# Decoder of six layers on 8 cores: one shared schedule of steps against a list of finer steps for each engine

### What does this kernel compute?

```python
# layer 0
x = ln(x + attn(x))            # 16 heads of 16, causal softmax
x = ln(x + xattn(x, ctx))      # 32 heads of 8, axial rope on q and k, softmax over 128 context tokens
x = ln(x + moe_ffn(x))         # 256 -> 1024 -> 256 gelu, top-2 of 8 low-rank experts (R = 8)
# layer 1
x = ln(x + latent_attn(x))     # 16 heads, q rank 128, kv rank 64, shared rope key, causal softmax
x = ln(x + xattn(x, ctx))      # as above
x = ln(x + bit_ffn(x))         # gate/value/out with 8-bit rows and ternary weights, silu gate

def xattn(x, ctx):
    q = rope((x @ Wq).reshape(b, n, 32, 8)); k, v = split(ctx @ Wkv); k = rope(k)
    w = softmax(einsum('bqhd,bkhd->bhqk', q, k) * scale)
    return einsum('bhqk,bkhd->bqhd', w, v).reshape(b, n, 256) @ Wout + bout
```

### What was edited?

Each engine gets a list of its own, in which a token is the unit's letter (a, b: self; c, d: cross; e, f: lora; g, h: latent; i, j: cross; k, l: bit; the first letter of a pair is sequence 0) and the step. Steps are cut finer: PT into two halves of 2 heads each (on TensorE and ScalarE), the masked keys of POOL into single blocks of 4 heads, the reciprocal and the product of the normalisation into two steps, the aggregation and the variance into two steps. In the routing steps `ru` of the lora stage the last wait of a part stands at the start of the next. A step name without a part on that engine does nothing there. Buffers, banks, shapes, semaphores' counts and arithmetic are the same.

```diff
--- before.py
+++ after.py
...
-START = ("warm0 xT warm1 qk qkT angles v S0 R0 M0 sines >xT X0 S1 R1 M1 >qk")
-SCHEDULE = [
...
-    "X1 >kx PT0 S2 R2 M2 prep0 <var PV0 X2 PT1 S3 R3 >kT M3 PO0 PV1 X3 PT2 S4 >v R4 M4 PO1 <xn PV2 X4 PT3 S5 "
-    "R5 M5 >xT PO2 PV3 X5 PT4 >q S6 R6 M6 PO3 PV4 X6 PT5 S7 >qT prep1 R7 M7 PO4 PV5 X7 PT6 >S0 PO5 PV6 >R0 PT7 "
-    ">M0 >X0 >S1 >R1 >M1 PO6 PV7 prep2",
-
...
-    "X1 PT0 <PO7 S2 <oT0 R2 M2 PV0 X2 PT1 S3 R3 M3 PO0 <y <stats PV1 X3 PT2 S4 R4 M4 PO1 PV2 X4 PT3 S5 R5 M5 "
-    "<var PO2 PV3 X5 PT4 S6 R6 M6 PO3 PV4 X6 PT5 S7 R7 M7 <xn PO4 PV5 X7 >quant0 PT6 PO5 PV6 PT7 >quant1 "
-    ">quant2 >quant3 PO6 PV7 >xqT PO7",
-    "GV0 <oT0 gate0 gate1 residual value0 GV1 GV2 <y <stats <var value1 <xn >quant0 >quant1 >quant2 >quant3 "
-    "GV3 >xqT hidden0 hidden1 hscale0 hscale1",
-
-    "residual GV0 GV1 GV2 GV3 gate0 gate1 value0 value1 <round0 hidden0 hidden1 <round1 <hT0 <hT1 hscale0 hscale1 "
-    "round0 <y round1 hT0 <stats <var hT1 <xn y stats var xn",
-]
...
-def order_of(phases):
-
-    units = [(ph, s) for ph in phases for s in range(NB)]
-    order = []
-    for u, line in [(0, START)] + list(enumerate(SCHEDULE)):
-        for name in line.split():
-            shift = {"<": -1, ">": 1}.get(name[0], 0)
-            ph, s = units[u + shift]
-            order.append((ph, s, name.lstrip("<>")))
-    return order
-
-
-def walk(phases, steps):
-
-    for ph, s, name in order_of(phases):
-        step = steps[ph.index].get(name.rstrip("0123456789"))
-        if step and name[-1].isdigit():
-            step(s, int(name[-1]))
-        elif step:
-            step(s)
+UNITS = "abcdefghijkl"
+
+
+ORDERS = {
+    "PE": (
+        "a.warm0 a.xT a.warm1 a.qk a.qkT a.v a.S0 a.S1 b.xT a.PT0 a.PT1 a.S2 b.qk a.S3 a.PT2 a.PT3 b.qkT a.PV0 "
...
+        "b.PO2 c.qT b.PV3 c.S0 b.PO3 d.kx c.S1 b.oT0 c.PT0 c.PT1 b.y d.kT c.S2 c.S3 c.prep0 c.PV0 c.PT2 d.v c.PT3 "
+        "c.S4 c.S5 c.prep1 c.PT4 c.PV1 c.PT5 c.PO0 c.PT6 c.S6 c.S7 c.PV2 d.xT c.PO1 c.PT7 c.PT8 d.q c.PT9 c.PV3 "
+        "c.PO2 c.PT10 c.PT11 c.PO3 c.PV4 d.qT c.PT12 c.PT13 c.PO4 d.S0 c.prep2 c.PV5 c.PV6 c.PT14 c.PO5 c.PT15 d.S1 "
+        "d.S2 c.PO6 c.PV7 d.PT0 d.PT1 c.PO7 c.oT0 d.PV0 d.PT2 c.y d.PT3 d.PO0 d.S3 d.S4 d.prep3 d.PV1 d.PT4 e.xT "
+        "d.PT5 e.ru0 d.PV2 d.prep4 d.PO1 d.PT6 d.S5 d.S6 d.prep5 d.PO2 d.PT7 d.PT8 d.PT9 d.PV3 d.S7 d.PT10 d.PO3 "
...
+        "i.S0 i.S1 h.oT0 j.kx h.oT1 i.PT0 i.PT1 i.S2 i.S3 h.y j.kT i.PT2 i.PT3 i.S4 i.S5 i.PV0 i.PV1 i.PT4 i.PT5 "
+        "f.ru2 i.PO0 j.v i.PT6 i.PT7 i.PO1 i.S6 i.PT8 j.xT i.PV2 i.PV3 j.q i.PT9 i.PT10 i.PO2 i.S7 i.PV4 i.PT11 "
+        "j.qT i.PT12 i.PO3 i.PO4 i.PT13 j.S0 j.S1 i.PV5 i.PV6 i.PT14 i.PO5 i.PT15 i.PO6 j.S2 j.PT0 j.S3 i.PV7 j.PT1 "
+        "j.PT2 i.PO7 j.PV0 j.PT3 j.S4 j.S5 j.PV1 i.oT0 j.PT4 j.PT5 j.PO0 j.PO1 i.y j.PT6 j.PV2 j.PT7 j.S6 j.S7 "
+        "e.ru2 j.PO2 j.PT8 j.PV3 j.PT9 j.PO3 j.PT10 j.PT11 j.PV4 j.PT12 f.ru1 j.PT13 j.PO4 j.PV5 j.PO5 j.PT14 "
+        "j.PT15 e.ru4 j.PV6 j.PV7 k.xqT j.PO6 j.PO7 k.GV0 f.ru4 k.GV1 k.GV2 j.oT0 j.y k.GV3 l.xqT l.GV0 l.GV1 l.GV2 "
+        "l.GV3 k.hT0 k.hT1 k.y l.hT0 l.hT1 l.y"),
+    "ACT": (
...
+        "d.v c.PV0 c.X3 g.PV0 c.PT4 c.prep1 c.PV1 c.PT5 e.ru1 g.PV2 c.PT6 c.X4 d.xT e.ru2 c.PT7 c.PT8 c.X5 c.PV2 "
+        "c.PT9 c.PV3 c.X6 c.PT10 c.PT11 c.PV4 d.qT c.PT12 c.PT13 c.X7 c.PV5 c.prep2 d.X0 c.PV6 c.PT14 c.PT15 c.PV7 "
...
+    "DVE": (
...
+        "b.rec0 b.o0 c.q b.rec1 b.rec2 b.o1 b.o2 c.R0 b.rec3 c.M0 b.o3 d.kx c.R1 c.M1 b.y b.stats b.aggr c.R2 c.R3 "
+        "c.M2 b.var c.M3 c.R4 c.R5 c.xT c.M4 c.M5 c.rec0 b.xn c.o0 c.R6 c.R7 c.rec1 c.M6 c.o1 d.q c.rec2 c.o2 "
+        "c.rec3 c.M7 c.o3 c.rec4 c.o4 d.R0 d.M0 c.rec5 c.o5 d.R1 c.rec6 d.M1 c.rec7 c.o6 c.o7 d.R2 d.M2 c.y d.rec0 "
...
+        "j.o7 k.gate0 h.xT k.gate1 k.value0 j.y j.stats j.aggr k.hidden0 j.var k.value1 j.xn l.quant0 l.quant1 "
+        "l.quant2 k.hidden1 l.quant3 k.hscale0 k.hscale1 l.gate0 l.value0 l.gate1 l.value1 k.round0 l.hidden0 "
+        "k.round1 l.hidden1 l.hscale0 l.hscale1 k.y k.stats l.round0 k.aggr i.xT l.round1 k.var k.xn l.y l.stats "
+        "l.aggr l.var l.xn"),
+    "POOL": (
+        "a.K0 a.v a.K1 b.K0 b.K1 b.qk c.kx b.v a.var c.qT c.K0 c.q c.K1 d.kx c.K2 c.K3 b.var d.K0 d.q d.K1 d.qT "
+        "d.K2 d.K3 c.var e.xT d.var e.D0 e.D1 e.var f.xT g.down g.norm g.vl g.Q0 g.Q1 f.D0 g.Q2 f.D1 g.Q3 f.var "
...
+def steps_of(engine):
+
+    return [(UNITS.index(token[0]), token[2:]) for token in ORDERS[engine].split()]
+
+
+def walk(engine, phases, steps):
+
+    for unit, name in steps_of(engine):
+        ph, s = phases[unit // NB], unit % NB
+        word = name.rstrip("0123456789")
+        if name == word:
+            steps[ph.index][word](s)
+        else:
+            steps[ph.index][word](s, int(name[len(word):]))
...
@@ -359,7 +360,7 @@
         N_CONST = len(CONST_TILES)
         weight_dmas = [[n for n in WEIGHT_NAMES if PHASE_OF[n.split("_")[0]] == p and n not in BIT_RAW + QKV]
                        for p in range(6)]
-        weight_count = [16 * len(names) for names in weight_dmas]
+        weight_count = [16 * (len(names) + (p == 3)) for p, names in enumerate(weight_dmas)]
 
         block = ctx.enter_context(nc.Block())
 
@@ -557,15 +558,15 @@
                                        keys.rearrange("p h t -> p (h t)"), start=not ph.causal, stop=True)
                     mm.then_inc(sem["s_ps"], 1)
 
-                def PT(s, g, ph=ph):
+                def PT(s, k, ph=ph):
+                    g, half = divmod(k, 2)
                     pe.wait_ge(sem["p_exp"], ph.at("p_exp", s, g))
-                    for j in range(HG):
-                        if j % 2 == 0 and ph.at("pT_sb", s, 2 * g - 2 + j // 2) > 0:
-                            pe.wait_ge(sem["pT_sb"], ph.at("pT_sb", s, 2 * g - 2 + j // 2))
-                        mm = pe.transpose(pT_bank[j // 2][:, j % 2 * T:(j % 2 + 1) * T], probs[:, g % 2, j, :],
+                    if ph.at("pT_sb", s, k - 2) > 0:
+                        pe.wait_ge(sem["pT_sb"], ph.at("pT_sb", s, k - 2))
+                    for j in (2 * half, 2 * half + 1):
+                        mm = pe.transpose(pT_bank[half][:, j % 2 * T:(j % 2 + 1) * T], probs[:, g % 2, j, :],
                                           ident[:, :])
-                        if j % 2:
-                            mm.then_inc(sem["pT_ps"], 1)
+                    mm.then_inc(sem["pT_ps"], 1)
 
                 def PV(s, g, ph=ph):
                     if g == 0:
...
@@ -842,14 +843,13 @@
                     nc.scalar.activation(probs[:, g % 2, :, :], shifted[:, g % 2, :, :], ACT.Exp,
                                          scale=float(ph.scale)).then_inc(sem["p_exp"], 1)
 
-                def PT(s, g, ph=ph):
-
+                def PT(s, k, ph=ph):
+                    g, half = divmod(k, 2)
                     if ph.at("pv_ps", s, g - 2) > 0:
                         act.wait_ge(sem["pv_ps"], ph.at("pv_ps", s, g - 2))
-                    for j in range(2):
-                        act.wait_ge(sem["pT_ps"], ph.at("pT_ps", s, 2 * g + j))
-                        nc.scalar.copy(probsT[:, g % 2, 2 * j:2 * j + 2, :].rearrange("p h t -> p (h t)"),
-                                       pT_bank[j][:, 0:2 * T]).then_inc(sem["pT_sb"], 1)
+                    act.wait_ge(sem["pT_ps"], ph.at("pT_ps", s, k))
+                    nc.scalar.copy(probsT[:, g % 2, 2 * half:2 * half + 2, :].rearrange("p h t -> p (h t)"),
+                                   pT_bank[half][:, 0:2 * T]).then_inc(sem["pT_sb"], 1)
 
                 def PV(s, g, ph=ph):
                     if ph.kind != "latent":
...
@@ -1088,7 +1088,7 @@
                         ins = V.tensor_scalar(w_bit[i], tile, -1.0, None, ALU.max)
                     ins.then_inc(wsum, 1)
 
-                def normalise(s, g, ph=ph):
+                def normalise(s, g, part, ph=ph):
 
                     dv = ph.dv
                     source = "pv_ps" if ph.kind == "latent" else "po_ps"
@@ -1099,7 +1099,9 @@
                         pv = pv_bank[g % 2][:, 0:HG * PVW].rearrange("p (h c) -> p h c", h=HG)
                     else:
                         pv = pv_bank[g % 2][:, T:2 * T].rearrange("p (h c) -> p h c", h=HG)
-                    V.reciprocal(rec[:, g % 2, :], pv[:, :, dv]).then_inc(sem["rec"], 1)
+                    if part == 0:
+                        V.reciprocal(rec[:, g % 2, :], pv[:, :, dv]).then_inc(sem["rec"], 1)
+                        return
                     dve.wait_ge(sem["rec"], ph.at("rec", s, g))
                     V.tensor_tensor(o_sb[:, s, HG * g * dv:HG * (g + 1) * dv].rearrange("p (h d) -> p h d", h=HG),
                                     pv[:, :, 0:dv], bc(rec[:, g % 2, :], 2, dv), ALU.mult).then_inc(sem["o_norm"], 1)
@@ -1108,6 +1110,7 @@
                     dve.wait_ge(sem["y_ps"], ph.at("y_ps", s))
                     dve.wait_ge(sem["xb_ready"], ph.at("xb_ready", s))
                     if ph.kind == "lora":
```

(77 more changed lines are left out.)

### Where does the old version spend its time?

How to read it: one execution, slowest core, us unless ns; L and a number is a source line. 1 busy time by engine, 2 the same in 40 slices (tenths; PEclk the granted TensorE clock), 3 DMA queues, 4 the chain that set the end, 5 groups by cost and what they waited for, 6 DMA issues and landing times.

```text
span 258.8 us, 4321 instructions; the slowest of 8 cores (254.4 to 258.8 us)
## 1 busy us (share of the span) xinstructions
PE 226.4 (87%) x1448; PEld 146.2 (57%) x1448; DVE 174.7 (68%) x452; ACT 121.7 (47%) x289; POOL 65.8 (25%) x89
## 2 busy tenths in 40 slices
PE   7669999999999998978899879989999999975562
PEld 7224445465644547957788778978656445442131
DVE  0193667568666872684388756788796886778983
ACT  2044455446465675477333135242354466564350
POOL 3040407316200000240365032357313700011001
PEclk9795999999999999999999999999999999999767
DMA  4789999200040008500000000000003100000001
GB/s 96 193 196 333 327 303 255 84 3 0 0 165 0 4 0 280 210 0 0 3 1 4 0 0 3 0 0 3 0 0 127 61 0 3 0 0 3 1 0 41
DMA packets 9365, 17.43 MB, mean 67 GB/s; under 512 B 4256, under 2 KB 6560, under 8 KB 8320
## 3 DMA queue, kind: packets, MB, share of 16 engines
q1 hardware_dynamic: 9344, 17.16, 21.4%
HBM read 16.89 MB, written 0.26 MB: 66 GB/s over the span
## 4 chain that ended last, share of the span: by engine, by line
PE 65%; DVE 15%; issue 7%; ACT 4%; POOL 4%; DMA 2%; SPq 0%; POOLq 0%; DVEq 0%; ACTq 0%
PE bank L556 15%; PE bank L565 8%; PE bank L589 6%; PE bank L729 3%; PE bank L634 3%; PE bank L521 3%; PE bank L525 3%; PE bank L464 3%; PE bank L596 3%; DMA w_self<-in_self_qkv 2%; PE bank L694 2%; POOL kdiag L1358 2%; PE bank L652 2%; PE bank L584 1%; PE bank L647 1%
## 5 line engine op out<-in xcount | busy, mean ns | idle before, releaser
L1059 DVE TENSOR_REDUCE row_max<-bank 128x4 f32<-128x512 f32 x48 | 33.0, 688 | 18.9 <-PE bank L556 17.5
L556 PE MATMUL bank<-kdiag,qkT 64*128 64x512 f32 x80 | 44.7, 652 | 0.3 <-issue 0.2
L842 ACT ACTIVATE probs<-shifted 128x512 f32<-128x512 f32 x48 | 30.3, 632 | 24.7 <-DVE shifted L1067 24.2
L1067 DVE TENSOR_TENSOR shifted<-bank,row_max 128x512 f32<-128x512 f32 x48 | 33.2, 691 | 4.2
L851 ACT COPY probsT<-bank 128x256 f32<-128x256 f32 x96 | 30.6, 370 | 7.0 <-PE bank L565 6.2
L1373 POOL TENSOR_TENSOR rs<-var,minus_half 128x1 f32<-128x1 f32 x12 | 6.6, 547 | 98.4 <-DVE var L1127 98.4
L565 PE MATMUL bank<-ident,probs 128*128 128x128 f32 x192 | 31.1, 285 | 0.0
L565 PEld LDWEIGHTS bank<-ident,probs 128*128 128x128 f32 x192 | 21.5, 143 | 8.5 <-issue 7.2
L859 ACT COPY ov_sb<-bank 128x128 f32<-128x128 f32 x40 | 10.6, 266 | 20.3 <-PE bank L589 19.5
L1358 POOL TENSOR_TENSOR kdiag<-qkT,cross_mask 128x512 f32<-128x512 f32 x16 | 17.2, 1105 | 3.1 <-ACT qkT L810 3.1
L589 PE MATMUL bank<-probsT,v_cross 128*32 128x128 f32 x256 | 15.3, 284 | 2.0 <-ACT probsT L851 1.7
(11 more groups left out here) (205 smaller groups left out, 430.2 us busy)
## 6 DMA issues: line engine op xcount, KB each, us to landing
raw<-in_lat_o SPq DMA_DIRECT2D x1, 2048.0 KB, 19.0
w_lora_w<-in_lora_w SPq DMA_DIRECT2D x1, 1280.0 KB, 20.8
raw<-in_lat_kv SPq DMA_DIRECT2D x1, 1024.0 KB, 9.5
w_lora_w<-in_lat_q SPq DMA_DIRECT2D x1, 1024.0 KB, 12.4
w_lora_w<-in_lora_w SPq DMA_DIRECT2D x1, 1024.0 KB, 4.8
raw<-in_bit_gate SPq DMA_DIRECT2D x1, 1024.0 KB, 7.2
raw<-in_bit_val SPq DMA_DIRECT2D x1, 1024.0 KB, 9.7
raw<-in_bit_out SPq DMA_DIRECT2D x1, 1024.0 KB, 12.0
```

Source lines behind the costliest of these rows:

```text
L556: mm = pe.matmul(sbank[:, :], qkT[rows, s, g * 2 // ph.groups, :], keys.rearrange("p h t -> p (h t)"), start=not ph.causal, stop=True)
L842: nc.scalar.activation(probs[:, g % 2, :, :], shifted[:, g % 2, :, :], ACT.Exp, scale=float(ph.scale)).then_inc(sem["p_exp"], 1)
L1059: V.tensor_reduce(row_max[:, g % 2, :], s_bank[g % 2][:, :].rearrange("p (h t) -> p h t", h=HG), AX_X, ALU.max).then_inc(sem["row_max"], 1)
L1067: V.tensor_tensor(shifted[:, g % 2, :, :], s_bank[g % 2][:, :].rearrange("p (h t) -> p h t", h=HG), bc(row_max[:, g % 2, :], 2, T), ALU.su ...
```

### How long did it take before?

| what | value |
| --- | --- |
| time, median of 3 runs | 262.73 us (261.81 to 273.62) |
| profiled execution: its time | 260.89 us |
| profiled execution: span of the slowest core | 258.8 us (cores 254.4 to 258.8) |
| busy PE / DVE / ACT / POOL | 226.4 / 174.7 / 121.7 / 65.8 us |
| chain that ended last | PE 65%, DVE 15%, issue 7%, ACT 4%, POOL 4%, DMA 2% |
| largest lines of that chain | PE L556 15%, PE L565 8%, PE L589 6% |

### What was expected?

TensorE was taken to bound the kernel where the change acts. About 6 us from paired scores and 2 us from latent and LoRA gave 262.7 - 8 = about 255 us, range 248 to 262.

### What happened to the run time?

Run time went down by 7.2%.

| | before | after |
| --- | --- | --- |
| time, median | 262.28 us (261.81 to 273.62, 4 runs) | 243.49 us (241.96 to 243.64, 4 runs) |
| ratio, 95% interval | | 0.9276 (0.9224 to 0.9327) |
| spans of the cores | 254.4 to 258.8 us | 235.6 to 241.7 us |

A forecast was written before the change was run, and what follows sets the result against it.

The forecast's parts named there:

- neighbouring scores of opposite row halves overlap: Cross-attention on TensorE: twelve pairs of scores in opposite array-row halves, side by side, overlap, saving at most 12 x 1.12 = 13.4 us.
- something always stood between two scores before: Cross-attention on TensorE before the change: something always stands between two half-row scores, and each costs 1.12 us.
- only 6 of at most 13.4 us would show: Cross-attention pairs: two score banks force waits for subtractions, 3.9 against 4.5 us per two groups; about 0.5 us a pair.
- the freer order is worth about 2 us outside the cross stages: Latent and LoRA stretches: half groups and the freer VectorE order give perhaps 2 us more.
- splitting steps brings little: Finer steps: splitting removes no arithmetic; half groups counted only within the perhaps 2 us for latent and LoRA.
- the end stays as it is: End of the kernel: a chain of one sequence through VectorE and ScalarE stays about as long.
- static lists might stall each other, 268 us: Rival: no row-half overlap, lists stall around cross-attention's last y, 2 to 3 us lost; slower by over 2% had 0.09.

### Why was the prediction wrong?

The direction and the main mechanism were right, and the size was too small by more than half: 255 us was forecast, 243.49 us measured. The main cause of the gain is that in each of twelve places two cross-attention scores of opposite row halves now stand side by side in TensorE's list. With one other step put between the two of each pair, and nothing else changed, the changed kernel took 257.33 us, and the stretch from the first to the last normalised sequence 209.4 us in place of 196.6: 12.8 us, against a gain of 17.7 us in all. About 1 us of the 12.8 the kernel before had too, as one such pair already stood in it. The pairs need the new lists for this: put into the old order alone they gave 5.0 us, the new lists with the pairs split gave 4.8 us, and both together 17.7 us.

**That neighbouring scores of opposite row halves overlap: right.** A score takes 1.12 us alone, and two scores of opposite halves side by side take 1.13 us together in most places. With both scores of each pair moved to the same half and nothing else changed, a pair took 1.98 us, the kernel 251.81 us and the stretch 205.6 us in place of 196.5. So 9.1 of the 12.8 us come from the opposite halves. The rest comes with standing side by side at all: two scores of the same half took 1.98 us side by side and 2.24 us apart. The Trainium skill, page "TensorE: Matmul & The Clock Gate", section "Part 3: Packing small matmuls — row/col tiling", says that matmuls on different tiles of the array run concurrently, and the table of its section "🎯 Why this matters for your kernels" says that a matmul over 32 rows takes as long by itself as one over all 128. The first agrees with the 1.13 us for two scores. The second fits the 1.12 us for 512 columns over 64 rows, as a product of 256 columns over all 128 rows, also of two records, takes 0.60 us in the changed kernel.

**That something always stood between two scores before: wrong in one place.** The shared order already put the last score of one sequence right in front of the first of the next in the cross-attention of layer 1, and the two took 1.26 us there. The trace of the kernel before thus showed the overlap that the prediction only expected.

**That only 6 of at most 13.4 us would show: the step that failed.** The argument was that there are two score banks, so a pair must wait for both subtractions of the pair before: a loop of 3.9 us for two groups of heads, against 4.5 us, so about 0.5 us a pair (the two numbers give 0.6). The 4.5 us were twice a gap of 2.26 us between the starts of two scores, one of the shortest of that loop, where such gaps run up to 4.2 us. On average the kernel before took 43.94 us for the 16 groups of the first cross stage, 2.75 us a group, since projections, weight preparation and the neighbour's steps stand between them; after the change it takes 38.28 us, 2.39 us a group. The floor of 3.9 / 2 = 1.95 us a group lies well under both. In the changed kernel all twelve pairs take 1.13 to 1.27 us, so no bank held a second score up for more than 0.14 us, and TensorE stood idle in front of all scores for 1.3 us in sum. With the pairs split TensorE was 12.8 us busier, its idle time stayed at 19.4 to 19.5 us, and the time from first to last grew by 12.8 us: what TensorE saves here shows in full.

**Where such waits do appear.** With the same kind of pairs put into TensorE's part of the old shared order, and all else as before, the kernel took 256.13 us against 261.15, a gain of 5.0 us, near the 6 us of the forecast. There the second score of three of the twelve pairs came late, as the prediction has it, because VectorE hadn't yet freed its bank (1.83 to 2.13 us for a pair, 2.5 us in sum). But the larger part was lost elsewhere: TensorE's idle time rose by 5.5 us, most of it in front of the products with v, where the waits for ScalarE's copies grew from 1.7 to 5.2 us. That the two sizes are close is in part luck. The new lists together, TensorE's own among them, let nearly all of the gain through: row maxima and subtractions come in twos, and projections and other units' work fill TensorE meanwhile. Which of the lists does most of this was not isolated.

**That the freer order is worth about 2 us outside the cross stages: too small as well.** The lora and latent stages gained 5.4 us. 1.8 of them lie in the second latent sequence, where the first pairs of the next stage already run, and 1.35 of these went again with the scores in the same half. Core 0, kernel before and kernel after, from the end of cross-attention to the second sequence of the latent stage:

```profile
102.70:197.04 94.34, 85.51 (x596) 70.63 (x598) 69.39 (x152) 41.66 (x90) 34.57 (x39) 1.00 0.03 9
```

```profile
97.56:186.51 88.95, 84.56 (x595) 70.08 (x593) 65.84 (x154) 41.52 (x91) 33.71 (x40) 1.00 0.04 14
```

TensorE's work is nearly the same there, 85.5 and 84.6 us; its idle time fell from 8.8 to 4.4 us. With scores of the same half, and also with the pairs split, lora and the first latent sequence kept all their 3.6 us, so this is order and not overlap. With all fine steps joined again lora still kept its 2.4 us: there it is the order by itself, not the finer cut.

**That splitting steps brings little: half right.** Joining the halves of the transposes again cost nothing: 196.63 against 196.54 us. Joining the masked keys again cost about 5 us between first and last, because the sum of the next queries then stood behind four blocks of together 4.03 us: 1.3 us of waiting, 2.9 us of half clock behind that, and 1.0 us in the latent stage. This is what the cut is worth to these lists. It isn't what it added to the old kernel, in which the blocks were together too and that loss did not occur: there the sum was not yet ready to start when the four blocks ended, and waited another 0.65 us for VectorE. Core 0 of the kernel before:

```profile
38.41 4.08 POOL L1358 TENSOR_TENSOR kdiag<-qkT,cross_mask 128x512 f32<-128x512 f32 x4
43.14 0.72 POOL L1339 TENSOR_TENSOR qk<-rot_a,rot_b 128x256 f32<-128x256 f32 x1 [0.65 <-DVE rot_b L1017]
```

Joining everything cost 7.9 us. The 3 us beyond the keys, about 1.2 of them in the first latent sequence after the 0.4 of the halves, must come from reciprocals and products, variances, or from several of these together; no run isolates it.

**That the end stays as it is: right.** The bit stage took 18.32 us before and 18.76 us after.

**That static lists might stall each other, 268 us: did not happen.** TensorE's idle time fell in the whole stretch, from 23.4 to 20.1 us.

What stays open: with the pairs split, the new lists are still 4.8 us faster than the old order from first to last (209.4 against 214.2 us). 3.6 of them are lora and the first latent sequence. The other 1.2 are a balance of 5.1 us won in the cross stages and 3.8 us lost in the rest, and weren't taken apart. 3.3 of the 4.8 us are less idle time of TensorE, 1.5 us less busy time; on the way the products with v fell from 15.3 to 13.8 us and the transposes, now cut in halves, rose from 26.8 to 30.6 us.

### What carries over to other kernels?

Where a product uses half of the array's rows, put two of opposite halves and different banks side by side in TensorE's list, and give all engines orders that feed such pairs: the pairs alone brought 5 us here, inside fitting lists they carried 12.8. Size a limit (banks, buffers) against the average pace of the loop with all that stands in it, not against one short gap of the trace. Look in the trace of before for a place where the expected effect already occurs. Cut a long run of off-path work, here four masked-key blocks of one microsecond each, where a short step that TensorE waits for stands behind it; cutting the transposes, which nobody waits between, brought nothing.

### What did the runs show of the hardware?

- Two scores of 64 rows and 512 columns in float32 took 1.13 us side by side in opposite row halves, 1.98 us side by side in the same half, and 1.12 us each, 2.24 us in sum, with another step between them.
- A wait of 1.39 to 1.40 us and a few shorter gaps were followed by a granted clock of 0.50 on seven cores and of 1.00 on the eighth, of the same program in the same execution; the lower clock cost 2.9 us where the wait itself cost 1.3 us.
- Before the first normalised sequence the cores of one execution differ by up to 6 us (36.6 to 42.6 us in the changed kernel). The four whose granted clock stayed at 1.00 over the first 36 us got there after 36.6 to 37.8 us, the one with 0.81 after 42.6 us. Behind it they run nearly in step for almost 200 us.
- Two neighbouring groups of the products with v (16 records) stood in 0.65 us in the changed kernel, a single group (8 records) in 0.43 us. Two scores of the same half save about as much side by side, 0.26 us, so this doesn't show an overlap of column tiles.

```profile
67.51 0.65 PE L590 MATMUL bank<-probsT,v_cross 128*32 128x128 f32 x16
```
